# Scan state split by heads over the two partition halves, its products tiled over the array's halves

**Profile.** The page is one execution under the profiler, slowest core; times in us unless marked ns, Lnnn a source line. Parts: engine busy times, 40 slices in busy tenths (PEclk is TensorE's granted clock), DMA queues, the critical chain, the costliest instruction groups (busy, mean ns, idle before and its releaser), DMA issues.

```text
span 403.7 us, 6518 instructions; the slowest of 8 cores (396.8 to 403.7 us)
## 1 busy us (share of the span) xinstructions
PE 358.2 (89%) x2346; PEld 299.9 (74%) x2346; DVE 286.2 (71%) x810; ACT 211.0 (52%) x468; POOL 177.3 (44%) x153
## 2 busy tenths in 40 slices
PE   7787779799996996899999899899899999899982
PEld 4575547568675874688898788788689899699872
DVE  3677867557868476669778766787768877865674
ACT  1578458167351121458678647335458668643340
POOL 2213564255385178164685503015366686402030
PEclk9989989899996599699999999999899999999995
DMA  7900006000000000400000340023000000000001
GB/s 174 309 4 1 0 2 208 0 2 0 2 0 0 2 1 0 190 31 2 2 2 19 121 167 15 1 71 149 2 0 2 2 1 22 2 1 15 0 2 65
DMA packets 4902, 16.02 MB, mean 40 GB/s; under 512 B 646, under 2 KB 2054, under 8 KB 4358
## 3 DMA queue, kind: packets, MB, share of 16 engines
q1 hardware_dynamic: 4870, 15.60, 11.5%
HBM read 14.29 MB, written 0.66 MB: 37 GB/s over the span
## 4 chain that ended last, share of the span: by engine, by line
PE 54%; DVE 22%; ACT 9%; issue 7%; POOL 4%; DMA 2%; SPq 1%; POOLq 0%; DVEq 0%; ACTq 0%
PE psum L1380 9%; PE psum L389 8%; PE psum L391 7%; PE psum L390 7%; PE psum L1367 4%; PE psum L1354 4%; DVE cacc L858 4%; PE psum L563 2%; DVE gg L1844 2%; ACT ggT_hi L1815 2%; DMA stage<-w_in 2%; PE psum L552 2%; DVE ggT_lo L1850 1%; PE psum L1312 1%; DVE Pm L1528 1%
## 5 line engine op out<-in xcount | busy, mean ns | idle before, releaser
L1445 ACT ACTIVATE Pm<-Pm,nb,s8q 128x256 f32<-128x256 f32 x80 | 47.1, 590 | 18.4 <-DVE nb L1533 18.4
L1380 PE MATMUL psum<-V,PT 128*128 128x64 f32 x320 | 37.7, 272 | 0.0
L1380 PEld LDWEIGHTS psum<-V,PT 128*128 128x128 f32 x320 | 37.1, 192 | 0.0
L1600 POOL TENSOR_TENSOR t<-t 128x512 f32<-128x512 f32 x11 | 14.2, 1289 | 42.8 <-DVE t L1293 42.8
L389 PE MATMUL psum<-hnT_hi,w_hi 128*128 128x384 f32 (+3 forms) x88 | 28.5, 324 | 2.4 <-DVE hnT_lo L1726 2.4
L858 DVE SCALAR_TENSOR_TENSOR cacc<-convx,msm,cacc 128x256 f32<-128x256 f32 x36 | 27.6, 770 | 3.5 <-ACT cacc L679 2.6
L1528 DVE CUSTOM_DVE_ANT_0 Pm<-psum,mask_sets 128x256 f32<-128x256 f32 x80 | 29.1, 420 | 0.0
L389 PE MATMUL psum<-wqkv_hi,hT_hi 128*128 128x512 f32 x64 | 28.6, 446 | 0.4 <-DVE kT_lo L1510 0.4
L1815 ACT ACTIVATE ggT_hi<-gg 128x384 fp32r<-128x384 f32 (+3 forms) x24 | 11.3, 471 | 32.0 <-DVE gg L1844 32.0
L441 PE MATMUL psum<-idle_data,ones 128*64 128x256 f32 x98 | 25.2, 413 | 2.6 <-DVE ones L1027 2.5
L390 PE MATMUL psum<-hnT_lo,w_hi 128*128 128x384 f32 (+3 forms) x88 | 27.2, 309 | 0.0
(11 more groups left out here) (243 smaller groups left out, 1151.2 us busy)
## 6 DMA issues: line engine op xcount, KB each, us to landing
stage<-wqkv SPq DMA_DIRECT2D x2, 1536.0 KB, 7.9
stage<-w SPq DMA_DIRECT2D x2, 1386.0 KB, 5.8
tab<-rot SPq DMA_DIRECT2D x2, 768.0 KB, 11.0
stage<-w SPq DMA_DIRECT2D x2, 768.0 KB, 7.5
stage<-w_in SPq DMA_DIRECT2D x2, 612.0 KB, 7.8
xin<-x_in SPq DMA_DIRECT2D x4, 256.0 KB, 10.0
stage<-wo SPq DMA_DIRECT2D x2, 512.0 KB, 9.2
stage<-w_out SPq DMA_DIRECT2D x1, 512.0 KB, 10.1
```

The costliest lines, as they stand in the source:

```text
L1380: last = pe.matmul(psum[:, 2, head * DH:(head + 1) * DH], PT[:, 4 * g + 2 * j + a2, s, :], V[:, s, head * DH:(head + 1) * DH], start=s == ...
L1445: last = act.activation(Pm[:, at, :, :], Pm[:, at, :, :], ACT.Exp, bias=nb[:, head:head + 1], scale=s8q[:, head:head + 1], accum_out=rs[:, ...
```

**Timings so far.**

| | before |
|---|---|
| time, median of 3 (us) | 407.0 (405.73 to 408.53) |
| profiled execution, its time (us) | 405.52 |
| its span on the slowest core, core 0 (us) | 403.7 |
| spans of the 8 cores (us) | 396.8 to 403.7 |
| mean granted TensorE clock of the cores | 0.942 to 0.967 |
| TensorE busy | 358.2 us, 89% |
| VectorE busy | 286.2 us, 71% |
| ScalarE busy | 211.0 us, 52% |
| GpSimd busy | 177.3 us, 44% |
| chain that ended last | TensorE 54%, VectorE 22%, ScalarE 9%, issue 7%, GpSimd 4% |

**Computes.**

```python
A_bar = jnp.exp(A[None, None, :] * dt)                       # one decay per token and head
Bu = Bh[:, :, :, None, :] * (dt[..., None, None] * xh[..., None])
_, states = jax.lax.associative_scan(_binary_op, (A_bar[..., None, None], Bu), axis=1)
y = jnp.einsum('bthpn,bthn->bthp', states, Ch).reshape(b, T, D_INNER)
y = y * jax.nn.silu(gate)
y = y @ w_out
```

**Patch.** The state's 8 heads are split in two sets of 4: the first set stands on partitions 0 to 63, the second on 64 to 127, each with 256 columns. C is projected twice, so that it stands on both halves as well (the padding columns of the weights carry it). `to_state` and the total decay become two products that write the two partition halves; `from_state` becomes two products that read them, into banks 0 and 3. VectorE's `yi` becomes two operations. Since bank 0 is now used, `from_state` waits for `xdt` of the next tile, and its call moves behind `conv_input(g, 2)` and `decay_sums`.

```diff
-            CT = [mb(f"CT{b}", [NS, MW]) for b in range(2)]
+            CT = [mb(f"CT{b}", [P, MW]) for b in range(2)]
-            etot = mb("etot", [NS, MH])
+            etot = mb("etot", [P, HALF_HEADS])
-            st = [mb(f"st{b}", [NS, MH, MP]) for b in range(2)]
-            std = mb("std", [NS, MH, MP])
+            st = [mb(f"st{b}", [P, HALF_HEADS, MP]) for b in range(2)]
+            std = mb("std", [P, HALF_HEADS, MP])
...
# TensorE, small_sums
-                last = pe.matmul(psum[0:NS, 4, P + 2 * MH:P + 3 * MH], ones64[:], dtA[b][:, t, :], start=True, stop=True)
+                for i in range(2):
+                    last = pe.matmul(psum[NS * i:NS * i + NS, 4, P + 2 * MH:P + 2 * MH + HALF_HEADS], ones64[:],
+                                     dtA[b][:, t, HALF_HEADS * i:HALF_HEADS * (i + 1)], start=True, stop=True, skip_group_check=True)
# TensorE, from_state
-                pe.matmul(psum[:, 3, :], CT[b][:, t * P:(t + 1) * P], st[n % 2][:], start=True, stop=True).then_inc(m_yinter, 1)
+                pe.wait_ge(m_xdt, min(n + 2, TILES))
+                for i in range(2):
+                    half = slice(NS * i, NS * i + NS)
+                    last = pe.matmul(psum[:, 3 * i, 0:STATE_W], CT[b][half, t * P:(t + 1) * P], st[n % 2][half, :, :],
+                                     start=True, stop=True, skip_group_check=True)
+                last.then_inc(m_yinter, 1)
# TensorE, to_state
-                pe.matmul(psum[0:NS, 0, :], Btok[b][:, t, :], xw[:], start=True, stop=True).then_inc(m_dst, 1)
+                for i in range(2):
+                    last = pe.matmul(psum[NS * i:NS * i + NS, 0, 0:STATE_W], Btok[b][:, t, :], xw[:, HALF_HEADS * i:HALF_HEADS * (i + 1), :],
+                                     start=True, stop=True, skip_group_check=True)
+                last.then_inc(m_dst, 1)
# TensorE, slot
-                if of >= NSTATE:
-                    from_state(of, of // MT % 2, of % MT)
                 if half == 1:
                     conv_input(g, 2)
                 if NSTATE <= into < TILES:
                     decay_sums(into)
+                if of >= NSTATE:
+                    from_state(of, of // MT % 2, of % MT)
# TensorE, behind the last slot
-            pe.wait_ge(m_xdt, TILES)
+            pe.wait_ge(m_yi, ONE + TILES - NSTATE)
             first_transposes(pe, 0)
# VectorE, from_state
-                ve.tensor_tensor(yi[:], psum[:, 3, :].rearrange("p (h d) -> p h d", h=MH),
-                                 ecum[n % 2][:, 0, :].unsqueeze(2).broadcast_to([P, MH, MP]), ALU.mult).then_inc(m_yi, 1)
+                for i in range(2):
+                    heads = slice(HALF_HEADS * i, HALF_HEADS * (i + 1))
+                    last = ve.tensor_tensor(yi[:, heads, :], psum[:, 3 * i, 0:STATE_W].rearrange("p (h d) -> p h d", h=HALF_HEADS),
+                                            ecum[n % 2][:, 0, heads].unsqueeze(2).broadcast_to([P, HALF_HEADS, MP]), ALU.mult)
+                last.then_inc(m_yi, 1)
# VectorE, to_state
-                ve.tensor_tensor(st[(n + 1) % 2][:], std[:], psum[0:NS, 0, :].rearrange("p (h d) -> p h d", h=MH), ALU.add).then_inc(m_st, 1)
+                ve.tensor_tensor(st[(n + 1) % 2][:], std[:], psum[:, 0, 0:STATE_W].rearrange("p (h d) -> p h d", h=HALF_HEADS), ALU.add).then_inc(m_st, 1)
# GpSimd, scan
-                gp.tensor_tensor(std[:], st[n % 2][:], etot[:].unsqueeze(2).broadcast_to([NS, MH, MP]), ALU.mult).then_inc(m_std, 1)
+                gp.tensor_tensor(std[:], st[n % 2][:], etot[:].unsqueeze(2).broadcast_to([P, HALF_HEADS, MP]), ALU.mult).then_inc(m_std, 1)
```

More of the change, by code:

```diff
@@ L42 @@
 MP = DI // MH
+HALF_HEADS = MH // 2
+STATE_W = HALF_HEADS * MP
 TAPS = 4
@@ L525, in small_sums @@
                     pe.wait_ge(m_c_sb, n // MT)
-                    last = pe.matmul(psum[:, 4, 0:P], BdtT[b][0:NS, tok], CT[b][:, tok], start=True, stop=True)
+                    last = pe.matmul(psum[:, 4, 0:P], BdtT[b][0:NS, tok], CT[b][0:NS, tok], start=True, stop=True)
                 last.then_inc(m_small, 1)
@@ L700, in c_states @@
                 act.wait_ge(m_c, g)
-                act.activation(CT[b][:], psum[0:NS, 6, 0:MW], ACT.Copy).then_inc(m_c_sb, 1)
+                act.activation(CT[b][:], psum[:, 6, 0:MW], ACT.Copy).then_inc(m_c_sb, 1)
             def gate(g, b, t):
@@ L723, in small_decays @@
                     act.activation(ecum[n % 2][:, 1, :], psum[:, 4, P + MH:P + 2 * MH], ACT.Exp)
-                act.activation(etot[:], psum[0:NS, 4, P + 2 * MH:P + 3 * MH], ACT.Exp).then_inc(m_ecum, 1)
+                act.activation(etot[:], psum[:, 4, P + 2 * MH:P + 2 * MH + HALF_HEADS], ACT.Exp).then_inc(m_ecum, 1)
             def decays(n):
@@ L2068, in laid_out @@
     w_in = np.concatenate([w_in[:, :2 * DI], w_in[:, 2 * DI + MH:after], w_in[:, 2 * DI:2 * DI + MH], w_in[:, after:],
-                           np.zeros((D, PROJ_PAD - PROJ), w_in.dtype)], 1)
+                           w_in[:, after:]], 1)
     msmall = np.concatenate([column(get("L0_attn_norm_scale")), *[column(row) for row in get("L0_attn_conv_weight")],
```

**After the run.** The edit saved 1.2% of the run time.

The changed kernel takes 403.35 us (median) against 408.24 us for the kernel before on the same chip: a ratio of 0.9875 (95% interval 0.983 to 0.9921), about 5.1 us less. Two of its five executions (422.28 and 428.41 us) were slow ones, with one die at a lower clock, and the ratio is one of fast executions.

A forecast was written before the change was run, and what follows sets the result against it. It took the scan, about the first 150 of 404 us, as bound by a nearly slackless chain of waits through TensorE and VectorE; 3.2 + 0.75 - 1.5 + 1.2 gave about 3.6 us, partly absorbed by GpSimd: 404 us, 398.5 to 409.

The forecast's parts named there:

- GpSimd's state decay: In the scan stage on GpSimd: the decay of the state halves, off the chain of waits; no time was given for it.
- Shorter products: State product and line 556 in the scan, each as two overlapping half-array products: 0.4 us off each, 8 x 0.4 = 3.2 us.
- State sum: VectorE in the scan: the sum shrinks from 0.67 to about 0.42 us, three in the chain, 0.75 us gained.
- costs: In the scan: yi as two operations and a second small-total product, about 0.15 us each; 1.5 us lost if half shows.
- Order: Convolution input and decay sums come about 1 us earlier before Lx; counted 0.4 us in three tiles, 1.2 us gained.
- The way to a slower kernel: Scan: halves do not overlap, within waits for yi in six tiles, TensorE's lower clock lasts longer: 410 us; slower by over 1% 0.17.

**Why the prediction was right in its number, and what its sum left out.**

The forecast was 404 us, from a sum of -3.6 us in the scan; measured were 403.35 us against 408.24 us, 1.25% less (0.8 to 1.7%). The direction held, although "within 1%" had the larger chance (0.45) and "faster by over 1%" 0.38. That the total came so close is luck: one large term was missing, others were too big or had the wrong sign, and a loss behind the scan took part of the gain back.

The gain lies between the first transposes of tile 1 and of tile 7. At like clock (cores on which TensorE's lower clock cost nothing in that stretch) it took 80.4 us before and 74.9 us after, 5.5 us less.

- **The main cause was not in the sum.** The prediction wrote that GpSimd's state decay "halves too, off the chain", and gave it no price. This is the step that failed: the decay made the largest part of the 5.5 us, about 3.9 us, in two ways. First, it now covers 128 partitions instead of 64. VectorE's operations with both inputs in SBUF had stood until GpSimd's whole row of operations was through, and now get in between them: the one that splits the output weights (wout_lo) went from 3.98 to 1.71 us, one operation of the convolution from 4.85 to 0.71 us, and the stretch from tile 1 to tile 3 from 27.0 to 23.1 us. With only the decay of the kernel before run over 128 partitions, at unchanged length, that stretch took 24.0 us, and tiles 1 to 7 78.5 us, 1.9 us less than before. With a 64-partition operation added behind the decay of the changed kernel it took 28.1 us and the kernel 407.63 us. Second, the decay is shorter: doubled in length in the changed kernel, still on 128 partitions, it made tiles 1 to 7 2.0 us longer (76.9 us). Off the chain meant only that no one waited for the decay's result; as part of GpSimd's row of operations it held the chain up all the same.
- **Shorter products (3.2 us forecast).** The size of one was right: 0.4 us off each, 1.05 to 0.65 and 1.00 to 0.58 us, so the halves do run side by side. The Trainium skill, page "TensorE: Matmul & The Clock Gate", section "Part 3: Packing small matmuls — row/col tiling", says that products on separate tiles of the array run concurrently; the trace agrees, as two halves one after the other would have taken the old time. The sum of them was too big: with a product that nobody reads put in front of each pair, so that a pair took about the old time, tiles 1 to 7 took 77.2 us, 2.3 us more. The prediction counted the state product in the chain of all six tiles; the chain that it read holds it in five.
- **State sum (0.75 us forecast) and costs (1.5 us).** The state sum took 415 instead of 674 ns, and yi two times 418 instead of 684 ns, as priced. The second product for the small total, priced at 0.15 us, cost nothing: from the start of the first of them to the next product it was 0.21 to 0.22 us before and after. And 0.15 us for yi in six tiles and for the small total in eight is 2.1 us, half of which is about 1 us and not 1.5.
- **Order (1.2 us forecast as a gain).** With the call of `from_state` moved in the kernel before and nothing else, tiles 1 to 7 took 80.9 us at like clock, 0.5 us more: VectorE still does yi (the state's part of the output) before Lx (the decays that `within`, the product within the tile, waits for), and yi comes later.

These parts, 1.9, 2.0, 2.3 and -0.5 us, make 5.7 us; each was measured beside a different rest, so they need not add up to 5.5.

- **The way to a slower kernel** (the halves do not overlap, `within` waits for yi, TensorE stands longer at its lower clock) was half right. The halves do overlap, but the moved product, which now waits for the next tile's xdt (its weighted input, from VectorE), is a new wait at the end of the scan, and the transposes behind it (line 583 after) wait with it. Chain of waits before, core 2, and after, core 0, in the slot that takes in tile 7:

```profile
121.74 0.60 DVE xdt L895
122.34 0.61 DVE yi L912
...
123.09 2.96 PE psum L563 x16
```

```profile
115.74 0.61 DVE xdt L907
116.35 0.14 issue
116.49 1.23 PE psum L559 x4
117.71 1.04 PE psum L583 x4
118.76 3.61 PE psum L575 x16
```

From the start of xdt to the start of `within` it is 1.43 us on all 8 cores before. After, it is 3.06 us on core 0, at the lower clock, and 2.54 us on core 3, where the product ran at the higher one. With the call moved alone, in the kernel before and without the wait for xdt, it is 1.43 us on all 8 cores, so the delay comes with the wait. From tile 7 to the first score product the kernel lost 1.8 us (46.3 to 48.1 us), with no more time at the lower clock than before (17.7 against 18.7 us); that this wait makes up the whole loss is read from the trace and not shown.

**What stays open: the clock.** From tile 7 to the first score product TensorE stood at the lower clock for 5.6 to 21.1 us in the eight kernels that were profiled (before, after and six variants), and the stretch took 40.9 to 49.1 us, by and large longer as that time grew. Kernel before, two cores, TensorE in stretches of 5 us (busy us, instructions, granted clock):

```profile
120.00:125.00 5.00, 1.91 (x13) 0.88 0.00 0
125.00:130.00 5.00, 5.00 (x19) 0.50 0.00 0
130.00:135.00 5.00, 5.00 (x23) 0.50 0.01 3
```

```profile
120.00:125.00 5.00, 1.94 (x16) 0.99 0.00 0
125.00:130.00 5.00, 5.00 (x24) 0.67 0.00 0
130.00:135.00 5.00, 4.27 (x34) 1.00 0.01 3
```

Core 2 (shown first) and core 1 are at the same place at 120 us and then leave TensorE idle for 3.1 us of 5; core 2 stays at the lower clock for 17 us, core 1 for 3.4 us, and core 1 ends 5.4 us earlier (402.2 and 396.8 us). So the totals of the experiments carry a part that none of them is seen to set. Two variants came out faster than the changed kernel and were quicker in this stretch: the kernel before with the decay of half the heads left out (400.94 us; 40.9 us here), and the changed kernel with the old time of the products put back (399.85 us; 44.9 us here, although tiles 1 to 7 took 2.3 us more). Most of the total gain of the kernel before run with the decay on 128 partitions (403.04 us) also lies here: 42.2 against 46.3 us. The cause is therefore shown by the stretch from tile 1 to 3 and the operations in it, in both directions, and by tiles 1 to 7 at like clock, more firmly than by any total. Those figures come from one profiled execution of each kernel.

**What to carry to other kernels.**

An engine off the chain of waits can still hold the chain up through what it shares with another: look at VectorE operations with two SBUF inputs that take several times their median, and at what GpSimd runs under them. Where GpSimd runs several operations back to back, try letting each cover all 128 partitions, even if half of them are padding, and compare VectorE's longest operations before and after. Here that alone was worth 3.0 us in the stretch where VectorE stood longest, and 1.9 us from tile 1 to tile 7. And cut the span at marks of the program, with the granted clock of each part, before a difference of 1% is given to a cause or a cause is dismissed: with the products' old time put back the whole kernel was faster, and the part where they stand was slower.

**What the hardware showed that was not expected.**

- In these kernels a GpSimd operation on 64 partitions keeps VectorE's two-input operations out until the whole following row of GpSimd operations has ended (4.85 us through three of them); the same operation on 128 partitions, longer or shorter, lets VectorE in at the next boundary (0.28 us after it the standing operation ends). A possible reason, argued only, starts from the Trainium skill, page "GPSIMD Engine Reference", section "2.1 Instruction dispatch", which says that each of eight cores works on its own 16 partitions. With 64 partitions half of the cores would have no data, and if they went ahead into the next operation, there would be no moment between two operations at which none of them holds the port. No run here shows the cores singly.
- More work on TensorE gave a faster kernel. With 13 products added to the changed kernel that nobody reads, it took 399.85 us (0.9803 of the kernel before, 0.9779 to 0.9828) against 0.9875 (0.983 to 0.9921) without them. Tiles 1 to 7 took 2.3 us more at like clock; tile 7 to the first score product took 3.2 us less, with 12.2 instead of 17.7 us at the lower clock. Why the clock fell for a shorter time stays open.
